# The five engines' programs of a pairwise-product kernel: issued by plain function calls, without a block around them

## The chip, the cores and the metric

The kernel runs on the 8 cores of one Trainium2 chip. Each core computes its own 64 of the 512 batch rows, and no core talks to another. The metric is the device time of the slowest core, in microseconds (us), as the median of several executions.

## The reference

Cut to what matters:

```python
def _L0_rec_ref(inputs_A, inputs_B, W):        # A, B: (512, 32, 64); W: (32, 64, 64); f32
    proj = jnp.einsum('bfe,fde->bfd', inputs_A, W)
    B_, F_, E_ = inputs_A.shape
    p = proj[:, :, None, :] * inputs_B[:, None, :, :]
    return p.reshape(B_, F_ * F_, E_)           # (512, 1024, 64)
```

Each of the 32 features of A is projected by its own 64x64 matrix, and each projection is multiplied, element by element, with all 32 features of B. The inputs of one core are 1.57 MB, its output is 16.78 MB, so the kernel is mostly a writer.

## The kernel before

The host lays the inputs of a core out as one array of 128 partitions and cuts it into three: `head` (the first pair of features with its weights, and half of B), `middle` and `far`. The features are worked on in 16 pairs. For a pair TensorE makes the projections into PSUM, VectorE multiplies them with B into a region of `products_sb` that belongs to this pair alone (the whole output of a core stays in SBUF, so no buffer is used twice), and a DMA stores that region. The first pair is cut into three pieces, so there are 18 pieces (`PIECES`), 18 multiplications and 18 stores.

Each engine has one program, and the semaphores alone order the work between them:

- SyncE (SP) issues the three loads (L79 to L81) and then waits until all 18 stores have landed, at L82: `sp.wait_ge(stored, 16 * len(PIECES))`.
- ScalarE (ACT) does no arithmetic. It waits for each piece (`products_ready`) and issues its store (L89).
- GpSimd (POOL) waits for `far` and copies part of A twice beside itself into `a_twice` (L95), once.
- TensorE (PE) waits for `head`, for `middle` and for POOL's copy in turn, and makes the projections (L106, L122).
- VectorE (DVE) makes the 18 products (L136). DVE's first one waits for `head` and for the first projection (L142).

The programs stand in functions that are handed to a block object, `nc.Block()`. In the built program this makes of each engine's work a piece of code of its own: the engine branches from the common beginning to its piece, and from its piece to a common end. When the block is left, the common end holds a meeting of the five engines, which the profile puts down to L51, the `with ExitStack()` line. It works with two semaphores. PE, DVE, ACT and SP each execute a DRAIN that raises the first of them (96); POOL waits, with an EVENT_SEMAPHORE, until all four have done so, and raises the second (97) with another; PE, DVE, ACT and SP each wait for the second with an EVENT_SEMAPHORE. A meeting of the same form stands at the very beginning of the program. It is made by the constructor of the program object (L162), ahead of any line of the kernel, and is not touched here.

SP's wait at L82 is not an instruction of its own in the built program. It rides on SP's branch to the common end, which therefore is profiled as a COMPARE_BRANCH of L51.

Of the kernel before, what the change touches and what calls it, by code (L numbers as in the profile page):

```python
# [38 lines left out]
def piece_spans():  # L39

    spans, at = [], 0
    for _, g0, g1 in PIECES:
        spans.append((at, at + 2 * (g1 - g0) * E))
        at = spans[-1][1]
    return spans


def projected_pairwise_products(nc, head, middle, far, out):
    SPANS = piece_spans()

    with ExitStack() as ctx:  # L51
        def sb(name, shape):
            return ctx.enter_context(nc.sbuf_tensor(name, shape, F32))

        def sem(name):
            return ctx.enter_context(nc.semaphore(name))

        inputs_sb = sb("inputs_sb", [P, IN_ALL])
        b_sb = inputs_sb[:, AW:AW + G * E]
        aw_sb = inputs_sb[:, AW + G * E:].rearrange("p (j c) -> p j c", c=AW)  # L60

        a_twice = sb("a_twice", [P, PAIRS - DOUBLED, 2, ROWS])
        products = sb("products_sb", [P, SPANS[-1][1]])

        ps_proj = ctx.enter_context(nc.psum_tensor("ps_proj", [P, len(GROUPS), 2, PSUM_BANK], F32))

        head_loaded = sem("head_loaded")
        middle_loaded = sem("middle_loaded")
        far_loaded = sem("far_loaded")
        a_doubled = sem("a_doubled")  # L70
        proj_ready = sem("proj_ready")
        products_ready = sem("products_ready")
        stored = sem("stored")

        block = ctx.enter_context(nc.Block())

        @block.sync
        def _(sp):
            sp.dma_start(inputs_sb[:, 0:IN_HEAD], head[:, :]).then_inc(head_loaded, 16)  # L79
            sp.dma_start(inputs_sb[:, IN_HEAD:IN_MIDDLE], middle[:, :]).then_inc(middle_loaded, 16)  # L80
            sp.dma_start(inputs_sb[:, IN_MIDDLE:], far[:, :]).then_inc(far_loaded, 16)  # L81
            sp.wait_ge(stored, 16 * len(PIECES))  # L82

        @block.scalar
        def _(act):
            for n, (a, z) in enumerate(SPANS):
                act.wait_ge(products_ready, n + 1)
                place = out[a * P:z * P].rearrange("(p c) -> p c", p=P)
                act.dma_start(place, products[:, a:z]).then_inc(stored, 16)  # L89

        @block.gpsimd
        def _(pool):
            pool.wait_ge(far_loaded, 16)
            once = aw_sb[:, DOUBLED - 1:, 0:ROWS].rearrange("p j (o r) -> p j o r", o=1)
            nc.gpsimd.tensor_copy(  # L95
                a_twice[:, :, :, :],
                once.to_broadcast([P, PAIRS - DOUBLED, 2, ROWS])).then_inc(a_doubled, 1)

        @block.tensor
        def _(pe):  # L100
            def quadrants(q, k, aw):

                for h in range(2):
                    rows = slice(h * E, (h + 1) * E)
                    for half in range(2):
                        last = nc.tensor.matmul(  # L106
                            ps_proj[half * ROWS:(half + 1) * ROWS, q, h, k * E:(k + 1) * E],
                            aw[rows, 0:ROWS], aw[rows, ROWS:AW], start=True, stop=True)
                return last

            pe.wait_ge(head_loaded, 16)
            quadrants(0, 0, inputs_sb[:, 0:AW]).then_inc(proj_ready, 1)
            pe.wait_ge(middle_loaded, 16)
            for k, j in enumerate(GROUPS[1]):
                last = quadrants(1, k, aw_sb[:, j - 1, :])
            last.then_inc(proj_ready, 1)
            pe.wait_ge(a_doubled, 1)
            for q in (2, 3):
                for k, j in enumerate(GROUPS[q]):
                    for h in range(2):  # L120
                        rows = slice(h * E, (h + 1) * E)
                        last = nc.tensor.matmul(  # L122
                            ps_proj[:, q, h, k * E:(k + 1) * E],
                            a_twice[rows, j - DOUBLED, :, :].rearrange("p o r -> p (o r)"),
                            aw_sb[rows, j - 1, ROWS:AW], start=True, stop=True)
                last.then_inc(proj_ready, 1)

        @block.vector
        def _(dve):
            def multiply(n, q, k):  # L130
                _, g0, g1 = PIECES[n]
                a, z = SPANS[n]
                shape = [P, 2, g1 - g0, E]
                proj = ps_proj[:, q, :, k * E:(k + 1) * E].rearrange("p h (o e) -> p h o e", o=1)
                b = b_sb[:, g0 * E:g1 * E].rearrange("p (o g e) -> p o g e", o=1, e=E)
                nc.vector.tensor_tensor(  # L136
                    products[:, a:z].rearrange("p (h g e) -> p h g e", h=2, e=E),
                    proj.to_broadcast(shape), b.to_broadcast(shape),
                    ALU.mult).then_inc(products_ready, 1)

            dve.wait_ge(head_loaded, 16)
            dve.wait_ge(proj_ready, 1)  # L142
            multiply(0, 0, 0)
            multiply(1, 0, 0)
            dve.wait_ge(middle_loaded, 16)
            multiply(2, 0, 0)
            for q in (1, 2, 3):
                dve.wait_ge(proj_ready, q + 1)
                for k, j in enumerate(GROUPS[q]):
                    multiply(j + 2, q, k)  # L150


# [37 lines left out]
```

## Time and profile before

| | |
|---|---|
| median of 3 runs | 58.65 us (58.55 to 58.87) |
| profiled execution, its own time | 58.4 us |
| its span, first to last instruction of the program, slowest core (core 4) | 56.6 us |
| spans of the 8 cores | 55.6 to 56.6 us |
| granted TensorE clock | 1.0 on all cores |
| busy: DVE, PE, POOL | 63%, 12%, 3% |
| HBM traffic of a core | 1.57 MB read, 16.78 MB written, 324 GB/s over the span |

The span is what the trace shows of the program itself. The time of the execution is 1.8 us longer than the span of its slowest core: this part lies around the program, and no row shows an instruction in it. In the views below a q behind an engine's name (SPq, POOLq) means the engine's sequencer, which handles waits, branches, drains and DMA issues; PEldq is TensorE's. In the list of one line's instructions the columns are line, engine, operation, count, then shortest/median/longest duration in ns, then the starts of the first and the last of them in us.

### The profile page before, as it was taken

The page shows a single profiled execution, that of the slowest core. Times are in us where ns is not written, and L with a number is a line of the kernel's source. Part 1 is how long each engine was busy: PE and PEld are TensorE (multiplying, and loading weights), DVE is VectorE, ACT ScalarE, POOL GpSimd, SP SyncE. Part 2 cuts the span into 40 slices and gives each one's busy share as a digit, 9 for nine tenths or more (in the row PEclk, how much of TensorE's full clock was granted, in tenths as well). Part 3 has the DMA queues.
Part 4 walks back from the last instruction along what each step waited for, and adds up shares of the span by engine and source line. Part 5 has one row for each costly group of instructions (what it writes and reads, how often), then busy time and mean ns, then how long its engine had stood idle before and what let it go on. Part 6 is the DMA issues. An engine that isn't in the chain of part 4 may idle for free.

```text
span 56.6 us, 229 instructions; the slowest of 8 cores (55.6 to 56.6 us)
## 1 busy us (share of the span) xinstructions
PE 6.8 (12%) x80; PEld 6.2 (11%) x80; DVE 35.5 (63%) x18; POOL 1.7 (3%) x5
## 2 busy tenths in 40 slices
PE   0021060199960000000000000000000000000000
PEld 0020050199950000000000000000000000000000
DVE  0007199999999999999999999999920000000000
POOL 1000001800000000000000000000000000000000
DMA  0594989799999999999999999999999999999990
GB/s 0 166 263 107 245 359 408 292 382 446 382 359 342 359 365 342 347 365 347 347 336 359 353 370 353 353 353 336 347 342 371 359 336 359 359 330 353 353 388 35
DMA packets 3024, 18.35 MB, mean 324 GB/s; under 512 B 336, under 2 KB 336, under 8 KB 1104
## 3 DMA queue, kind: packets, MB, share of 16 engines
q10 hardware_dynamic: 2592, 16.78, 83.0%
q1 hardware_dynamic: 432, 1.57, 10.5%
HBM read 1.57 MB, written 16.78 MB: 324 GB/s over the span
## 4 chain that ended last, share of the span: by engine, by line
DVE 57%; DMA 11%; DVEq 4%; SPq 1%; issue 0%
DVE products_sb L136 57%; DMA inputs_sb<-middle 11%; DVEq L51 4%; SPq L79 1%
## 5 line engine op out<-in xcount | busy, mean ns | idle before, releaser
L136 DVE TENSOR_TENSOR products_sb<-ps_proj,inputs_sb 128x2048 f32<-128x2048 f32 (+2 forms) x18 | 35.5, 2045 | 5.9 <-PE ps_proj L106 4.6
L122 PE MATMUL ps_proj<-inputs_sb,a_twice 64*128 64x64 f32 x48 | 5.4, 420 | 3.0 <-POOL a_twice L95 3.0
L122 PEld LDWEIGHTS ps_proj<-inputs_sb,a_twice 64*128 64x128 f32 x48 | 5.2, 329 | 3.2 <-POOL a_twice L95 3.2
L106 PE MATMUL ps_proj<-inputs_sb 64*64 64x64 f32 x32 | 1.4, 324 | 6.7 <-DMA inputs_sb<-head 4.0
L106 PEld LDWEIGHTS ps_proj<-inputs_sb 64*64 64x64 f32 x32 | 1.0, 213 | 6.9 <-DMA inputs_sb<-head 4.0
L95 POOL COPY a_twice<-inputs_sb 128x1536 f32<-128x1536 f32 x1 | 1.5, 1462 | 9.2 <-DMA inputs_sb<-far 9.2
L162 POOL MEMSET const-float32-0.0<- 128x1 f32 x1 | 0.1, 98 | 0.2 <-issue 0.2
L162 POOL MEMSET const-bfloat16-1.0<- 128x1 bf16 x1 | 0.1, 101 | 0.0
L162 POOL MEMSET const-uint8-127<- 128x1 uint8 x1 | 0.1, 101 | 0.0
L162 POOL MEMSET const-float32-1.0<- 128x1 f32 x1 | 0.1, 98 | 0.0
## 6 DMA issues: line engine op xcount, KB each, us to landing
products<-products_sb ACTq DMA_DIRECT2D x15, 1024.0 KB, 9.8
inputs_sb<-far SPq DMA_DIRECT2D x1, 768.0 KB, 7.9
products<-products_sb ACTq DMA_DIRECT2D x2, 256.0 KB, 4.8
products<-products_sb ACTq DMA_DIRECT2D x1, 512.0 KB, 3.7
inputs_sb<-middle SPq DMA_DIRECT2D x1, 448.0 KB, 6.0
inputs_sb<-head SPq DMA_DIRECT2D x1, 320.0 KB, 3.2
```

The lines of the kernel that those rows point to most:

```text
L51: with ExitStack() as ctx:
L79: sp.dma_start(inputs_sb[:, 0:IN_HEAD], head[:, :]).then_inc(head_loaded, 16)
L95: nc.gpsimd.tensor_copy(a_twice[:, :, :, :], once.to_broadcast([P, PAIRS - DOUBLED, 2, ROWS])).then_inc(a_doubled, 1)
L106: last = nc.tensor.matmul(ps_proj[half * ROWS:(half + 1) * ROWS, q, h, k * E:(k + 1) * E], aw[rows, 0:ROWS], aw[rows, ROWS:AW], start=True ...
L122: last = nc.tensor.matmul(ps_proj[:, q, h, k * E:(k + 1) * E], a_twice[rows, j - DOUBLED, :, :].rearrange("p o r -> p (o r)"), aw_sb[rows, ...
L136: nc.vector.tensor_tensor(products[:, a:z].rearrange("p (h g e) -> p h g e", h=2, e=E), proj.to_broadcast(shape), b.to_broadcast(shape), A ...
L162: nc = bacc.Bacc("TRN2", target_bir_lowering=False, num_devices=CORES)
```

## The change

The block is no longer made. The five functions get names, the same bodies as before, and are called one by one at the end with the engine as argument. Nothing inside them is altered.

```diff
-        block = ctx.enter_context(nc.Block())
-
-        @block.sync
-        def _(sp):
+        def sync_program(sp):
             sp.dma_start(inputs_sb[:, 0:IN_HEAD], head[:, :]).then_inc(head_loaded, 16)
             sp.dma_start(inputs_sb[:, IN_HEAD:IN_MIDDLE], middle[:, :]).then_inc(middle_loaded, 16)
             sp.dma_start(inputs_sb[:, IN_MIDDLE:], far[:, :]).then_inc(far_loaded, 16)
             sp.wait_ge(stored, 16 * len(PIECES))
 
-        @block.scalar
-        def _(act):
+        def scalar_program(act):
...
-        @block.gpsimd
-        def _(pool):
+        def gpsimd_program(pool):
...
-        @block.tensor
-        def _(pe):
+        def tensor_program(pe):
...
-        @block.vector
-        def _(dve):
+        def vector_program(dve):
...
+
+        sync_program(nc.sync)
+        tensor_program(nc.tensor)
+        vector_program(nc.vector)
+        scalar_program(nc.scalar)
+        gpsimd_program(nc.gpsimd)
```

In the built program this shows on each engine in the same way. Here is SP, whole; lines of the new file have other numbers, and the drains and semaphore instructions of the two meetings are not among these rows:

```order
-L77 UNCONDITIONAL_BRANCH
-L79 DMA inputs_sb<-head 128x640
-L80 DMA inputs_sb<-middle 128x896
-L81 DMA inputs_sb<-far 128x1536
-L51 UNCONDITIONAL_BRANCH
+L76 DMA inputs_sb<-head 128x640
+L77 DMA inputs_sb<-middle 128x896
+L78 DMA inputs_sb<-far 128x1536
```

The branch ahead of the first load and the one behind the last are gone, and the three loads stand in the same order. With the second branch goes the carrier of the wait for the stores, which becomes an EVENT_SEMAPHORE of its own, SP's last instruction. The same on ACT, whole:

```order
-L84 UNCONDITIONAL_BRANCH
-L89 DMA products<-products_sb 128x512 x2
-L89 DMA products<-products_sb 128x1024
-L89 DMA products<-products_sb 128x2048 x15
-L51 UNCONDITIONAL_BRANCH
+L85 DMA products<-products_sb 128x512 x2
+L85 DMA products<-products_sb 128x1024
+L85 DMA products<-products_sb 128x2048 x15
```

The 18 stores keep their order and sizes. The meeting of L51 (four DRAINs with their EVENT_SEMAPHOREs, and POOL's DRAIN with its two EVENT_SEMAPHOREs) is in the program before and not in the changed one; the meeting of the beginning is in both.

## Rows read from the trace of the kernel before

**Rows 1.** Spans of the cores, of the whole program.

```profile
core 0: 56.5 us, clock 1.000
core 1: 56.4 us, clock 1.000
core 2: 56.4 us, clock 1.000
core 3: 56.1 us, clock 1.000
core 4: 56.6 us, clock 1.000
core 5: 55.6 us, clock 1.000
```

**Rows 2.** Busy time by stretch, core 4, the columns in the first row.

```profile
core 4: us, PE busy (x) PEld busy (x) DVE busy (x) POOL busy (x), PEclk, DMA share, GB/s
41.00:50.00 9.00, 0.00 (x0) 0.00 (x0) 0.40 (x1) 0.00 (x0) 1.00 1.01 353
55.50:55.80 0.30, 0.00 (x0) 0.00 (x0) 0.00 (x0) 0.00 (x0) 1.00 0.01 0
55.80:56.20 0.40, 0.00 (x0) 0.00 (x0) 0.00 (x0) 0.00 (x0) 1.00 0.00 0
```

**Rows 3.** Waits of SP's sequencer: us in total, times, longest.

```profile
SPq L51 <- DMA products<-products_sb: 54.2, 1, 54.2
...
SPq L51 <- PEq L51: 0.2, 1, 0.2
```

**Rows 4.** Instructions of line L51, the meeting at the end.

```profile
L51 POOLq EVENT_SEMAPHORE  x2: 17/17/17, 56.4 to 56.5; - x2
L51 POOLq DRAIN  x1: 1551/1551/1551, 9.6 to 9.6; - x1
L51 PEldq DRAIN  x1: 2380/2380/2380, 14.2 to 14.2; - x1
L51 DVEq DRAIN  x1: 24842/24842/24842, 16.6 to 16.6; - x1
L51 ACTq DRAIN  x1: 153/153/153, 41.8 to 41.8; - x1
L51 SPq COMPARE_BRANCH  x1: 33/33/33, 56.2 to 56.2; - x1
L51 SPq DRAIN  x1: 7/7/7, 56.4 to 56.4; - x1
L51 SPq EVENT_SEMAPHORE  x1: 17/17/17, 56.5 to 56.5; - x1
L51 ACTq EVENT_SEMAPHORE  x1: 17/17/17, 56.5 to 56.5; - x1
L51 DVEq EVENT_SEMAPHORE  x1: 21/21/21, 56.6 to 56.6; - x1
L51 PEldq EVENT_SEMAPHORE  x1: 51/51/51, 56.6 to 56.6; - x1
```

**Rows 5.** What stands on L51 in the stretch 56.0 to 56.23.

```profile
nothing on L51; most used: []
```

**Rows 6.** The chain that ended last, its beginning: start us, us, what.

```profile
0.68 0.07 issue
0.74 0.37 SPq L79
1.11 0.05 issue
```

**Rows 7.** Sequencer instructions of line L162, the meeting at the beginning.

```profile
L162 SPq DRAIN  x1: 7/7/7, 0.0 to 0.0; - x1
L162 DVEq DRAIN  x1: 10/10/10, 0.1 to 0.1; - x1
...
L162 PEldq DRAIN  x1: 8/8/8, 0.3 to 0.3; - x1
...
L162 SPq EVENT_SEMAPHORE  x1: 17/17/17, 0.7 to 0.7; - x1
```

## The prediction

> **What bounds the kernel now.** I read the views from the end of the program backwards, because the change touches almost nothing but its end. First the cores: all have a granted clock of 1.000 and spans between 55.6 and 56.6 us, and core 4 is the slowest [rows 1]. The differences between cores come from when their loads land; nothing that is changed stands there. Then the stretches: between 41 and 50 us the 16 DMA engines of core 4 are taken whole (share 1.01, 353 GB/s) while DVE works 0.40 us of 9 [rows 2]. So the last quarter of the program is stores alone. The data ends before 55.8, and then there is a quiet stretch, 55.80 to 56.20, in which nothing moves and nothing computes [rows 2]: the last store has no more bytes, and its completion is still on its way to SP. SP is the engine that waits for it, for 54.2 us in one wait [rows 3].
>
> Behind this wait stands the meeting of line L51. The reader should look at which engine is late for it [rows 4]. POOL, PE, DVE and ACT come to their DRAINs at 9.6, 14.2, 16.6 and 41.8 us. The long durations of three of these DRAINs (1551, 2380 and 24842 ns) are no cost: each is the rest of that engine's own work, and the last of them ends at 16.6 + 24.8 = 41.4, some 15 us before the end. SP comes last: its branch, which carries the wait for the stores, is released at 56.2, its DRAIN starts at 56.4, POOL's two EVENT_SEMAPHOREs at 56.4 and 56.5, and the four releases between 56.5 and 56.6. Every one of these steps lies on the path to the end, with no work of another engine beside it. The instructions are short (33, 7, 17, 17, 17, 21 and 51 ns); what costs is the way of a signal from one engine to the next and SP's way over the branch.
>
> **The change part by part.** *The meeting at the end goes.* The branch is released after 56.23, since the stretch up to there has nothing of L51 [rows 5], and it is listed at 56.2 [rows 4], so it is 56.23 to 56.25: 56.24. The span ends at 56.6 [rows 1, 4]. From the release to the end that is 56.60 - 56.24 = 0.36 us. In its place stands one bare wait; an EVENT_SEMAPHORE of SP takes 17 ns [rows 4]. Net 0.36 - 0.02 = 0.34 us, all of it on the path. With the tenths of the rows the bounds are 0.30 and 0.38. It is the same on each core (a program on each, and the wait for PE's side of the meeting in [rows 3] is 0.2 of it), so the slowest core stays the slowest.
>
> *What hid behind the wait stays hidden.* Four engines now end their programs between 11 and 42 us instead of waiting in the meeting. That costs nothing and gains nothing while the stores run: none of them has work left. Safety rests on SP alone, which still ends only when all 18 stores have landed.
>
> *The branches at the beginning go.* SP comes out of the first meeting at 0.68, and its first DMA issue starts at 0.74: 0.07 us in which the branch is [rows 6]. Between the first and the second issue, with no branch between them, there are 0.05 us [rows 6]. So the branch is worth between 0 and 0.07, and nearest is the difference, 0.02 us. It would move everything behind it, since loads, first product and first store follow one another; so it is on the path. The branches of the other engines are hidden behind the loads, which take over 3 us. If that cover were gone each would cost the same 0.02.
>
> *The order of the calls.* The five functions are called in another order than they stood in. Each engine has its own stream, whose order is unchanged, so this costs nothing.
>
> *What lies around the program.* The profiled time is 58.4 us for a span of 56.6; 1.8 us lie outside, and no row shows them. Some of this stands behind the program, and each of the five engines has to get through it. Before, the meeting releases all five together, at 56.5 to 56.6 [rows 4], so whichever has the longest way through sets the end. Now four are through up to 40 us early, and only SP's own way counts. How much shorter it is has to be bounded. Nearest is the other side of the program: there the engines come out of what stands ahead of it at different times, SP first at 0.0, DVE at 0.1 and PE last at 0.3 [rows 7]. If the ways out at the end differ as the ways in do, and SP's is the shortest, up to 0.3 us are gained; if SP's is the longest, or if the engines meet at once anyway, 0. A loss would need a step that SP alone now does and did not before; apart from the bare wait, counted above, I see none. I take the middle, 0.15, as nothing tells which end is nearer.
>
> The Trainium skill ("Runtime: NRT & Kernel Launch", the launch sequence) says that the runtime puts a barrier of its own behind the kernel, passed from engine to engine at about 44 ns a hop. By this, with the other four standing there, up to four hops could fall out, 0.18 us, an estimate from that page, and the sum would be 58.1 as well; no row here shows that barrier.
>
> *Sum.* 0.34 + 0.02 + 0.15 = 0.51 us less. For the profiled execution that is 58.4 - 0.51 = 57.9. The median of the runs, 58.65, is 0.25 above this one execution, and the change is as large there: 58.65 - 0.51 = 58.14, so **58.1 us**, or 0.9% less. A difference of 0.5%, here 0.29 us, is about what a measurement of this kernel can tell from no change.
>
> **The rivals.**
>
> *A: the span shrinks, the time does not follow.* The 0.34 us of the meeting are given back outside the span. This would be so if the way out has a fixed part that started with the engines' early arrival at the DRAIN, or if SP has to load or jump at its end and did this before in the shadow of the meeting. For it speaks that SP needs 0.15 us from its branch to its DRAIN (56.24 to 56.4 [rows 4]), a jump that may simply move behind the program. Against it: before, that jump was followed by the way out too. With half given back the time is 58.65 - 0.17 - 0.02 = 58.5, with all of it 58.6.
>
> *B: the branches were worth more than the rows of the beginning tell.* The same 0.15 us from branch to DRAIN is seven times my 0.02. If a taken branch costs this on each engine, SP's at the beginning gives more, yet no more than the whole gap of 0.07 [rows 6]: 58.65 - 0.34 - 0.07 - 0.15 = 58.1. With the outside part at its bound of 0.3 it is 57.9. The Trainium skill has a rule on the same page (instruction fetch mechanics) that a taken branch to code outside the two pages held forces a fetch before the engine goes on. Here the whole gap of 0.07 is the ceiling at the beginning, so that rule adds no more than B does.
>
> *C: slower.* Four engines leave the program while stores still fill the DMA engines. If what they start behind the program moves data (code or tables of theirs, say), it goes between the stores on DMA engines that have nothing to spare, share 1.01 at 353 GB/s [rows 2]. It decides from the point where it costs the gain and 0.29 us more: 0.51 + 0.29 = 0.80 us, at 353 GB/s 0.28 MB a core. With 0.4 MB it costs 1.13 us and the time is 58.65 - 0.51 + 1.13 = 59.3. Against it: before, PE's, DVE's and ACT's sequencers stood in the meeting, and nothing in the trace shows such traffic at the start either; it would also have to come ahead of the end of all engines.
>
> *D: the change does not do what it says*, because the end of the program gets a meeting from elsewhere. The built program has none, so this has nearly no chance: 58.65.
>
> **How the numbers follow.** The forecast, with the outside term anywhere from 0 to 0.3: 58.65 - 0.34 - 0.02 = 58.29 down to 57.99. I give it 0.72. A has 0.15, B at its bound (57.9) 0.08, C 0.03, D 0.02. The runs of one kernel spread by 0.1 below and 0.2 above their median, so each case is widened by 0.1 to 0.15. The range then goes from 57.8 (B less 0.1) to 58.5 (the forecast's upper bound with spread, and the milder half of A), and leaves out the rest of A, C and D: about 0.15. Faster by over 0.5% means under 58.36: B, the forecast without the tail that its upper bound has through the spread (0.06), and a little of A (0.04) give 0.08 + 0.66 + 0.04 = 0.78. Slower: C, 0.03. Within 0.5%: the rest, 0.19.
>
> **What would show it.** In the changed profile no row of L51's kind is left at the end; the last instruction is SP's EVENT_SEMAPHORE of 17 ns, about 0.02 us before the end of the span, and the span of each core ends that much behind its last store's completion. The spans are 0.3 to 0.4 shorter at equal landing times of the loads. SP's first DMA issue starts at about 0.72 instead of 0.74. The outside term shows as the time less the span: 1.8 us before, 1.6 to 1.7 if I am right, over 1.8 for A. Stores at 353 GB/s as before speak against C; a lower rate, or stores that end later after the same start, would be C. The prediction is wrong if the time less the span grows by as much as the meeting took, or if the stretch from the first store to the last completion changes by more than 0.3 us.

## The result, and the profile after

The changed kernel takes 57.78 us (median of 6 runs, 57.63 to 58.13) against 58.69 for the kernel before (6 runs beside it, 58.36 to 58.92): ratio 0.985, 95% interval 0.9822 to 0.9879. Repeated later (e12 below) it was 58.01 against 58.67, ratio 0.988, 0.9848 to 0.9911. It is faster by 0.7 to 0.9 us, more than the 0.51 that the prediction summed up. A few executions in the experiments, e8's profiled one among them, took over 1.5% longer than the fastest of their kernel; the medians of times keep them and the ratios leave them out.

The spans do not show it at first sight. This is the slowest core of the profiled execution after, whose own time was 58.13:

```profile
core 4: 56.8 us, clock 1.000
```

The slowest span, 56.8, is longer than the 56.6 of [rows 1], and yet the execution is shorter, 58.13 against 58.4. So two quantities have to be kept apart, and both can be read without the noise of the loads and stores:

- *From the last store's landing to the end of the span.* The landing is the last semaphore event that a store's completion leaves in the trace. Before, it is 0.38 us ahead of the span's end on all eight cores; after, 0.03 on all eight. The trace keeps these times in ns, finer than the tenths of the lists.
- *Time less span*: an execution's time less the span of its slowest core. A span is listed to a tenth, so one value is good to 0.05 and a median over runs to less. Before: 1.80 in the profiled execution, and medians of 1.80, 1.78 and 1.78 in the 64 runs beside the experiments. After: 1.33 (6 runs, 1.30 to 1.36).

What answers to [rows 3] is SP's list of waits after; the wait for PE's side of the last meeting (0.2) is gone, and L161 is the meeting at the beginning, L162 before:

```profile
SPq L79 <- DMA products<-products_sb: 54.7, 1, 54.7
SPq L161 <- PEq L161: 0.7, 1, 0.7
```

What answers to [rows 4] is a single instruction, the list of line L79:

```profile
L79 SPq EVENT_SEMAPHORE  x1: 17/17/17, 56.8 to 56.8; - x1
```

It starts at the end of the 54.7 us of waiting, and the span ends with it. What answers to [rows 6], the beginning of the chain:

```profile
0.68 0.07 issue
0.74 0.37 SPq L76
1.11 0.05 issue
```

The first issue starts at 0.74 as before, to the hundredth. The stores run at the same rate as in [rows 2]:

```profile
41.00:50.00 9.00, 0.00 (x0) 0.00 (x0) 0.68 (x1) 0.00 (x0) 1.00 1.02 356
...
56.20:56.60 0.40, 0.00 (x0) 0.00 (x0) 0.00 (x0) 0.00 (x0) 1.00 0.00 0
```

There is also the same quiet stretch ahead of the end, here 56.20 to 56.60: the last store's completion is under way. The 0.35 us of the meeting are gone from the span, as forecast. Another 0.47 us are gone from the part around the program, three times what was forecast. The experiments are about this second part.

### The profile page after: what moved, and what is told of

The parts are those of the page before. It is cut to its first block, busy times and chain, and to the rows that moved or that the text cites. A ratio compares the mean times of both kernels' runs of the same rounds, so it can differ in the third digit from the quotient of the medians.

```text
span 56.8 us, 218 instructions; the slowest of 8 cores (54.8 to 56.8 us)
## 1 busy us (share of the span) xinstructions
PE 6.8 (12%) x80; PEld 6.2 (11%) x80; DVE 35.5 (62%) x18; POOL 1.7 (3%) x5
## 4 chain that ended last, share of the span: by engine, by line
DVE 60%; DMA 11%; SPq 1%; issue 0%
DVE products_sb L129 60%; DMA inputs_sb<-middle 11%; SPq L76 1%
## 5 line engine op out<-in xcount | busy, mean ns | idle before, releaser
L161 POOL MEMSET const-float32-0.0<- 128x1 f32 x1 | 0.1, 98 | 0.2 <-issue 0.2
L161 POOL MEMSET const-bfloat16-1.0<- 128x1 bf16 x1 | 0.1, 101 | 0.0
L161 POOL MEMSET const-uint8-127<- 128x1 uint8 x1 | 0.1, 101 | 0.0
L161 POOL MEMSET const-float32-1.0<- 128x1 f32 x1 | 0.1, 98 | 0.0
```

The source lines that it names most:

```text
L161: nc = bacc.Bacc("TRN2", target_bir_lowering=False, num_devices=CORES)
```

## The experiments

Theory 1 is about exposure: each engine has a way out of the program, of its own length, and the end is set by the last engine to finish its way out. The meeting releases all five together and behind the stores, so the longest way counts. Without it only SP's does. The first rival (theory 2) is that the part around the program got shorter because the program has no blocks and branches any more. A further one (theory 3) is a fixed order of engines behind the program, in which each passes a signal to the next, with a step each.

The kernels are named as edits of the changed one, unless said otherwise; most put a few lines behind the last of the five calls. The kernel before ran again beside each group: 58.56 us beside e1 to e4, 58.65 beside e5 to e8, 58.67 beside e9 to e12. Times of different groups are best compared by their ratios to it.

**e1: the meeting put back, without a block.**

```diff
         gpsimd_program(nc.gpsimd)
+        nc.all_engine_barrier()
```

> The changed kernel (plain functions, no branches) with the meeting of the five engines put back at its end. Theory 1, the way out: the meeting itself costs 0.36 less the 0.15 of the branch in the span, and, as it releases all five engines together, it exposes the slowest engine's way out again. Time less span of the slowest core: 1.8 us as before (changed kernel 1.33). Time: 57.78 + 0.2 + 0.47 = about 58.5. Theory 2, code layout: the part outside the span shrank because the program no longer consists of blocks with branches. Then time less span stays at 1.33 and the time is about 58.0.

Measured: 58.47 us, ratio to before 0.9983 (0.996 to 1.0007), time less span 1.81. No gain can be told any more, and the outside part is back at its old value without any block. Theory 2 falls. Line L150 of this kernel is the meeting, SP's wait (L79) stands ahead of it:

```profile
L79 SPq EVENT_SEMAPHORE  x1: 17/17/17, 56.5 to 56.5; - x1
```

```profile
L150 POOLq EVENT_SEMAPHORE  x2: 17/17/17, 56.6 to 56.7; - x2
...
L150 SPq DRAIN  x1: 7/7/7, 56.6 to 56.6; - x1
L150 SPq EVENT_SEMAPHORE  x1: 17/17/17, 56.8 to 56.8; - x1
...
L150 PEldq EVENT_SEMAPHORE  x1: 51/51/51, 56.8 to 56.8; - x1
```

From landing to the end are 0.29 us here on all cores, against 0.38 with the block. So the branch at the end cost 0.09 of the 0.38, not the 0.15 that the expectation took off, and the meeting itself adds 0.26 to the span, over the bare wait.

**e2, e3: POOL alone, PE alone also waits for the stores.** No engine meets another.

```diff
         gpsimd_program(nc.gpsimd)
+        nc.gpsimd.wait_ge(stored, 16 * len(PIECES))
```

This is e2; e3 has `nc.tensor` in the place of `nc.gpsimd`.

> The changed kernel, and POOL too waits for all stores at its end, with no meeting. Theory 1a, POOL's way out is the long one: time less span rises from 1.33 to about 1.7 to 1.8, the span is unchanged, time about 58.2. Theory 1b, another engine's is the long one, or they are all alike: 1.33 to 1.45. Theory 2, code layout: 1.33. Theory 3, a fixed order in which the engines are gone through behind the program: a small rise of one or two hops, under 0.1.

> The changed kernel, and PE too waits for all stores. Theory 1a, POOL is the long one: PE, whose own instructions are slower than the others' (51 ns against 17), may add 0.1 to 0.3 but less than POOL. Theory 3, an order of engines: PE, first or last in it, gives the largest rise of all, more than POOL. Theory 2: 1.33.

Measured: POOL 58.24 us, ratio 0.9964 (0.9937 to 0.9991), time less span 1.85 (1.81 to 1.91), a little above the 1.7 to 1.8 expected; PE 58.05 us, ratio 0.9912 (0.9886 to 0.9938), time less span 1.60 (1.55 to 1.61). One 17 ns instruction on POOL, which makes the span 0.01 us longer, brings back all of the 0.5 us. This is the whole of line L150 in e2; it starts where SP's own wait does:

```profile
L150 POOLq EVENT_SEMAPHORE  x1: 17/17/17, 56.5 to 56.5; - x1
```

POOL costs more than PE, against theory 3 in the form in which it was put down. An order that has POOL at its far end is not excluded by this.

**e4: all five engines wait, with no meeting.**

```diff
         gpsimd_program(nc.gpsimd)
+        for engine in (nc.tensor, nc.scalar, nc.gpsimd, nc.vector):
+            engine.wait_ge(stored, 16 * len(PIECES))
```

> The changed kernel, and all five engines wait for all stores, with no meeting. Theory 1: the part outside the span is back at 1.8 although there is neither a meeting nor a branch, and the span keeps its 0.35 gain: time about 58.3. Theory 2: 1.33, time about 57.8. If the meeting itself (its drains) made the part outside long: also 1.33.

Measured: 58.27 us, ratio 0.9947 (0.9928 to 0.9967), time less span 1.81. The lines of L151 show four waits side by side:

```profile
L151 ACTq EVENT_SEMAPHORE  x1: 17/17/17, 56.4 to 56.4; - x1
L151 POOLq EVENT_SEMAPHORE  x1: 17/17/17, 56.4 to 56.4; - x1
L151 PEldq EVENT_SEMAPHORE  x1: 51/51/51, 56.5 to 56.5; - x1
L151 DVEq EVENT_SEMAPHORE  x1: 21/21/21, 56.5 to 56.5; - x1
```

Neither drains nor a signal between the engines of the program are needed to lose the 0.5 us. And it is no more than POOL alone costs: the extra times of single engines (e2, e3, and e7 and e10 below) do not add up, the largest counts. That the ways out run side by side is the simplest reading of this, but not the only one. Were they passed through one after another in an order with POOL at the far end, the late POOL alone would cost as much as all five.

**e5: the same meeting, but ahead of SP's wait.** SP's wait is taken out of `sync_program` and stands behind the meeting.

```diff
-            sp.wait_ge(stored, 16 * len(PIECES))
...
         gpsimd_program(nc.gpsimd)
+        nc.all_engine_barrier()
+        nc.sync.wait_ge(stored, 16 * len(PIECES))
```

> The same instructions as in the changed kernel with the meeting put back, in another order: the meeting comes first (about 42 us, when ACT has issued its last store), and SP's wait for all stores stands behind it. Theory 1, exposure: the meeting and the four ways out are both hidden behind the stores, so time less span is 1.33 and the time that of the changed kernel, 57.8 (0.985 of before). If a meeting costs by being in the program, in whatever place: 58.0 to 58.5, time less span 1.8.

Measured: 57.76 us, ratio 0.9865 (0.9823 to 0.9907), time less span 1.31. This kernel has the instructions of e1, the meeting included, and the time of the changed kernel. SP's waits show where the meeting went:

```profile
SPq L149 <- PEq L149: 39.7, 1, 39.7
SPq L150 <- DMA products<-products_sb: 14.4, 1, 14.4
```

SP waits 39.7 us in the meeting, until ACT has issued its last store, and 14.4 us for the stores behind it. Only the second wait lies on the path.

**e6: a meeting of four, without POOL.**

```diff
+        arrived = sem("arrived")
+        released = sem("released")
...
         gpsimd_program(nc.gpsimd)
+        for engine in (nc.tensor, nc.scalar, nc.vector):
+            engine.drain().then_inc(arrived, 1)
+        nc.sync.wait_ge(arrived, 3)
+        nc.sync.sem_inc(released, 1)
+        for engine in (nc.tensor, nc.scalar, nc.vector):
+            engine.wait_ge(released, 1)
```

> The changed kernel with a meeting of four engines at its end (PE, ACT, DVE arrive, SP waits for the stores and for them, and releases them); POOL takes no part. Theory 1a, POOL's way out is the longest and PE's the next: time less span about 1.6, as with PE alone waiting (less the time by which PE's last instruction is the span's end), and not 1.8. If a meeting of engines as such lengthens what follows: 1.8.

Measured: 58.21 us, ratio 0.9916 (0.9886 to 0.9947), time less span 1.59: PE's value, not POOL's. The median is higher than e3's by 0.16 us, but from landing to the end it is 0.12 against 0.08, and the outside part is the same to 0.01; the two ran in different groups, and the ratios, 0.9916 and 0.9912, are alike.

**e7, e10: ACT, DVE also waits.** As e2, with `nc.scalar` and `nc.vector`.

> The changed kernel, and ACT too waits for all stores. POOL gave 1.85 and PE 1.60 where SP alone gives 1.33. If POOL and PE are special, ACT adds little: 1.33 to 1.45. If any second engine behind the stores costs about the same as PE: 1.6.

> The changed kernel, and DVE too waits for all stores. The four others so far, as time less span: SP alone 1.33, with ACT 1.47, with PE 1.60, with POOL 1.85. If only the engine's own way counts and DVE's sequencer is like ACT's: 1.35 to 1.5. If POOL alone is special and the rest goes by an order of engines, DVE is between SP and ACT or beyond POOL.

Measured: ACT 57.87 us, time less span 1.47 (1.45 to 1.48); DVE 58.13 us, time less span 1.40 (1.35 to 1.47). DVE's is inside the 1.35 to 1.5 expected for an engine's own way, ACT's just above the 1.33 to 1.45. But DVE's also lies between SP's and ACT's, where an order of engines would put it, so this run does not tell the two apart. DVE's median time is high although its outside part is small; its slowest spans were longer (median 56.75 against 56.4 for ACT), and only the time less span shows this.

**e8: two meetings in a row.**

> The changed kernel with two meetings of all five engines at its end. One meeting took 0.24 to 0.26 us from the release of SP's wait to the last release in the run with one. A second in a row adds about as much to the span: from the release of SP's wait to the end of the span about 0.5 us or slightly more, and time less span stays at 1.8, since the ways out are exposed but once: time about 58.47 + 0.25 = 58.7.

Measured: 58.81 us, ratio 1.0048 (1.0022 to 1.0075), time less span 1.77; from landing to the end 0.63 us on seven cores and 0.66 on core 4. The outside part stays, since the ways out are exposed once. The second meeting adds 0.63 - 0.29 = 0.34 to the span, not 0.25. In the first one four drains were long done and only SP was late. In the second all five engines come from the first, and PE's drain is the last, 0.10 us after PE's release and 0.07 after SP's drain; POOL's wait ends behind it. These are lines of it, L151:

```profile
L151 POOLq EVENT_SEMAPHORE  x2: 17/17/17, 58.1 to 58.2; - x2
...
L151 PEldq DRAIN  x1: 13/13/13, 58.1 to 58.1; - x1
```

**e9: the kernel before, its block, branches and meeting kept, and SP's wait behind the block.**

```diff
-        block = ctx.enter_context(nc.Block())
+        with nc.Block() as block:
...
-            sp.wait_ge(stored, 16 * len(PIECES))
...
+        nc.sync.wait_ge(stored, 16 * len(PIECES))
```

> The kernel before, with its block, its branches and its meeting, and one line moved: SP's wait for all stores stands behind the block. Theory 1, exposure: everything that the block adds is executed at about 42 us beside the stores, so time less span is 1.33 and the time 57.8, as in the changed kernel. Theory 2, code layout (blocks and branches as such make the part around the program long): time less span 1.8, time about 58.2.

Measured: 57.81 us, ratio 0.9861 (0.9834 to 0.9888), time less span 1.29. The list of L75, the block's line here, has every instruction of [rows 4] but the branch with SP's wait, and POOL's two semaphore instructions and the four releases stand 14 us earlier:

```profile
L75 POOLq EVENT_SEMAPHORE  x2: 17/17/17, 42.1 to 42.2; - x2
...
L75 ACTq DRAIN  x1: 152/152/152, 41.9 to 41.9; - x1
L75 SPq EVENT_SEMAPHORE  x1: 17/17/17, 42.3 to 42.3; - x1
...
L75 PEldq EVENT_SEMAPHORE  x1: 51/51/51, 42.3 to 42.3; - x1
```

One moved line gives the whole gain of the change.

**e11: the wait on ACT alone.** As e7, and SP's own wait is left out.

> The changed kernel with the wait for all stores on ACT alone; SP ends after its third load. If ACT's longer way out is what cost 0.14 when ACT waited too, the same 1.47 stands here, time about 57.9. If a second late engine costs, whichever it is, time less span is 1.33 here too. If ACT were the better place, below 1.33.

Measured: 58.03 us, time less span 1.47, the value that ACT and SP gave together. So the 0.14 belong to ACT, and nothing is due to a second engine being late. SP is the better place for the wait.

**e12: the changed kernel again.**

> The changed kernel once more, unaltered, beside the others on one chip. Time less span 1.33, ratio 0.985, and from the last store's landing to the end of the span 0.04 us on each core.

Measured: 58.01 us, ratio 0.988, time less span 1.33, landing to end 0.03.

Together, all in us. "Landing to end" is from the trace; the last column is time less span plus landing to end, less the 1.36 of the changed kernel. It is what the kernel's end costs, without the loads' and stores' spread. For the kernel before the 1.80 of its profiled execution is used; with the 1.78 of its later groups it is 0.80.

| who waits for the stores at the end | landing to end | time less span | end costs |
|---|---|---|---|
| SP (changed kernel; e12 the same) | 0.03 | 1.33 | 0 |
| SP, meeting ahead of it (e5) | 0.03 | 1.31 | 0.0 |
| SP, block ahead of it (e9) | 0.03 | 1.29 | 0.0 |
| SP, DVE (e10) | 0.05 | 1.40 | 0.09 |
| ACT (e11), SP and ACT (e7) | 0.04 | 1.47 | 0.15 |
| SP, PE (e3) | 0.08 | 1.60 | 0.32 |
| SP, and a meeting without POOL (e6) | 0.12 | 1.59 | 0.35 |
| SP, POOL (e2) | 0.04 | 1.85 | 0.53 |
| all five, no meeting (e4) | 0.08 | 1.81 | 0.53 |
| SP, and a meeting of five (e1) | 0.29 | 1.81 | 0.74 |
| kernel before | 0.38 | 1.80 | 0.82 |
| SP, and two meetings (e8) | 0.63 | 1.77 | 1.04 |

The end of the kernel before thus costs 0.82 us: 0.53 for POOL's way out, about 0.2 for the meeting (0.74 - 0.53) and 0.08 for the branch.

The traces also tell where the path runs. Take the sum of the two columns, from the landing to the end of the execution, less the point at which POOL's last instruction ends. POOL's last ends 0.04 us behind the landing in e2 and e4, 0.21 in e1, 0.30 before and 0.54 in e8; the rest is 1.85, 1.85, 1.90, 1.88 and 1.86 us. It is the same within 0.05 in all five, so POOL's last instruction accounts for the end in all five. PE's last instruction ends 0.38 behind the landing before, which with PE's 1.60 makes 1.98, 0.2 short of the 2.18 there. The last 0.09 us of the meeting, in which the four other engines are released, are therefore part of the span but not of the path to the end of the execution.

## Why the prediction came out as it did

The sign, the place and the likeliest case were right: the change removes work from behind the last store, and nothing replaces it. The size was not. The sum was 0.51, the end measured 0.82, and the measured 57.78 lies at the very low end of the range. That it lies there at all is luck: this end came from rival B, whose dear branches the runs did not show; the forecast's own lower bound was 57.99.

- *The meeting at the end, 0.34 us.* The size is right for the span: 0.38 became 0.03, 0.35 less. Of it the branch has 0.09. "All of it on the path" is not right. The path to the end of the execution leaves the meeting with POOL's last instruction, 0.30 behind the landing, where SP's now ends at 0.03: 0.26 us on the path. The releases behind it were covered by POOL's way out.
- *What hid behind the wait.* Right: POOL, PE, DVE and ACT end early and nobody waits for them.
- *The branches at the beginning, 0.02 us.* Wrong by its small size: 0. The first issue starts at 0.74 in both kernels. The gap of 0.07 ahead of it belongs to SP's way from its wait to an issue, branch or not.
- *What lies around the program, 0.15 us, bounds 0 and 0.3.* This is the step that failed. The mechanism was the right one (only SP's way out is left to count), but the term measured 0.47 and its upper bound was too low. Counted from POOL's last instruction, as the path runs, it is 0.55 (1.88 before against 1.33). The bound was taken from the spread of the engines at the beginning [rows 7], on the thought that the ways out differ as the ways in do. They do not. PE was the last in, at 0.3, and POOL came in at 0.1, with DVE; on the way out POOL costs the most, 0.53 more than SP, and PE 0.32. Sizing a term by the nearest row that looks alike was the mistake where no row showed it at all; with no row, the upper bound should have been much wider, up to a fair share of the 1.8 us outside. POOL's first row at the beginning, which [rows 7] leaves out:

```profile
L162 POOLq INC_SWDGE_SEM  x1: 27/27/27, 0.1 to 0.1; - x1
```

- *The rule of the Trainium skill* ("Runtime: NRT & Kernel Launch", the launch sequence), 44 ns a hop (the passing of a signal from one engine to the next) and so 0.18 us for four hops: the runs differ from this estimate. The page gives the hop for the barrier ahead of the kernel; taking it for the one behind was the prediction's step. The five single-engine cases go 0, 0.09, 0.15, 0.32 and 0.53 (SP, DVE, ACT, PE, POOL). Four equal steps of 0.04 do not make this row. Ways of each engine's own do, and so would an order of engines with unequal steps, the largest ahead of POOL: as only the latest counts in both, no run here tells one from the other.
- *Rival A*, that the 0.34 comes back outside: no, the outside part shrank. SP's jump had not been moved behind the program; it went.
- *Rival B*, that the branches are worth more: no at the beginning; in the meeting the branch was worth 0.09. The time of 57.9 that it gave is near what was measured, for another reason.
- *Rival C*, that the engines which leave early disturb the stores: nothing of it. From the first store's issue to the last landing the eight cores take 50.8 us in the mean in the changed kernel's first profile and 50.5 in its second (e12), and 50.4 in e4, where no engine leaves early; 50.3 before. By the prediction's own sign (a change of over 0.3 us) the first profile alone would have spoken against it, but the cores of one execution differ by 1 us and more in this. The spans of many executions are the better measure. Beside e12, the spans of all cores less the time from landing to end give a mean landing at 56.05 us before (15 executions), at 56.07 in e12 (6) and at 56.04 in e9 (6). So the stores end when they did before, and the 1.13 us of C are excluded.
- *Rival D*: no meeting is left in the profile.

What remains open is what the engines do on their ways out, whether they go them side by side or in an order, and why POOL's end costs the most. The trace has no instruction rows there. Whether POOL's cost depends on what it did before (one copy, four memsets) was not tried.

## What to carry to other kernels

A meeting of engines is cheap or dear by where it stands, not by being there: ahead of the last long wait it cost nothing here (e5, e9), behind it its steps are on the path up to the release of the engine with the longest way out, and it drags that way out with it. Let the one engine whose way out is shortest (here SP) do the last wait alone, as the last thing in the program, and let the others end when their work ends. Where a block with its meeting is wanted, for its structure, moving the final wait behind it gives the same time.

## What the runs showed of the hardware

- The part of an execution's time that lies outside the span of the program is not a constant: it was 1.3 to 1.85 us, set by which engine executes the program's last waits, as the table has it.
- One EVENT_SEMAPHORE of 17 ns on POOL at the end cost 0.53 us of time and made the span 0.01 us longer.
- A meeting of five adds 0.26 us to the span over a bare wait when four of the engines are there already, and 0.34 when all come from another meeting. To the time of the execution, by the table, it adds 0.21 (e1 against e4) and 0.30 (e8 against e1).
- The branch to the block's end, on which SP's wait rode, cost 0.09 us; the one at the beginning nothing that can be read.
